# Row-scale products moved from VectorE to GpSimd, the negated mean to ScalarE, and loops with fewer, longer bodies

## The chip, the cores and the metric

One core of a Trainium2 chip. The metric is the device time of one execution, in microseconds, as the median of three runs. Engines are named TensorE (PE in the rows), VectorE (DVE), ScalarE (ACT), GpSimd (POOL) and SyncE (SP, which only issues DMAs here). Each works through its own queue of instructions in order and waits on semaphores.

## The reference, cut to what matters

Two graph layers on 50000 nodes with 256 features and 25000 edges. The first is a graph transformer (two attention layers of width 128), the second a graph convolution:

```
h = relu(layernorm(x));  x = x + L0(h, edges)
h = relu(layernorm(x));  x = x + L1(h, edges)

L0: e0 = h @ W_P + b + W_pos
    twice: e = layernorm(segment_sum(attention * v) + e) * s + b     (nodes without edges: layernorm(e) * s + b)
    out = e @ inv_w + inv_b
L1: H = h / max(|h|, 1e-12);  XW = H @ W_gcn
    z_local = segment_sum(XW[src] * norm) + b_gcn
    z_global = beta / n * (H @ (H.T @ H) @ W_V)
    out = z / max(|z|, 1e-12)  with  z = relu(z_local + z_global)
```

Only a part of the nodes has edges. So each layer is done densely for all nodes as if they had none, and then again for the nodes with edges, whose rows are written over.

## The kernel before

Eight functions run one after another with a barrier between them: `weights`, `rank_edges` (sorts the edges), `dense_embed`, `unpack_lists`, `edge_attention` for layers 1 and 2, `dense_gcn`, `edge_gcn`. In the trace they begin at about 0, 17, 477, 1560, 1570, 2340, 3210 and 3700 us.

**Steps and loops.** Each of the five big stages is a software pipeline over groups: 98 groups of 512 nodes in the dense stages, 49 groups of 512 edges in the edge stages. Every engine has a function `step(s, m)`, which does its part of several groups at once: group s - A of stage part A, group s - B of part B, and so on (the letters are small constants, the lag in steps). `run_steps` (L85) writes the first `lo` steps as straight code, then a hardware loop over steps `lo` to `hi` whose body holds `unroll` steps, then the rest as straight code. Each engine has its own loop and its own branch back. The argument m is the step modulo a buffer count and picks slots when the code is built.

In `dense_embed` the loop runs from step 16 to 96 in bodies of 8, ten bodies and nine turns per engine (SyncE: 16 to 88, nine bodies). `edge_attention` has LO, HI = 13, 45 and `edge_gcn` 12, 44, each with four bodies of 8; `dense_gcn` has 8, 88, ten bodies of 8.

**The dense embedding, by part (lag in steps in brackets).** Load x (SyncE, two steps ahead). A (0): VectorE takes the statistics of x (`st<-xt`, L887). B (1): ScalarE makes `h0` = relu(x - mean) (L1032), TensorE transposes it (L1108), ScalarE copies it out as `hT` (L1057). Z (2): TensorE multiplies by W_P (L1098), VectorE scales and adds the bias to get `e0` (L970) and takes its statistics; GpSimd adds `bias2` to x in place (L862) and writes a column of `e0` (L864). L (3): GpSimd normalises, scales and shifts `e0` to `e1` (L848, L853, L855); SyncE stores `e0` and twice x. M (4): TensorE transposes `e1` (L1089), multiplies by `w2c` (L1116), SyncE stores `e1`. X (5): VectorE makes the new rows `x2` (L960) and their statistics. R (6): ScalarE makes `r` = relu(x2 - mean) (L1042) and the sum of its squares (L1064). H (7): norms and row scales, below. T (8): ScalarE makes `rw` = r * w (L1012), SyncE stores `x2`; one step later TensorE adds to H.T @ H (`ps_hth`, L1079).

**Part H.** For four rows per partition at a time, so on tiles of 128 x 4: VectorE makes `nrm`, its maximum with 1e-12 (L914), `inv` = 1/nrm (L929), then `k` = inv * rstd (L936), `kn` = k * a column of `aux` (L940) and `w` = kn * k (L945), each waiting for the one before. GpSimd copies `k` and another column of `aux` into the row of `x2` (L872, L873) and makes three more products there (L874, L876, L877); this section is the last of its step, behind the `xt` addition.

**Statistics.** At the end of its step VectorE signals `mv_ready` and writes the negated means of all four kinds, `nmean` (L994). ScalarE takes the roots (`std`, L1016 and L1017) at the head of its next step, behind `rw`. VectorE inverts them to `rstd` (L917), for which GpSimd's `n` (L848) waits.

The SyncE queue takes in each step: load x of two groups ahead, store `e0`, store x twice, store `e1`, store `x2`, each behind its own semaphore waits.

Of the kernel before, what the change touches and what calls it, by code (L numbers as in the profile page):

```python
# [655 lines left out]
def dense_embed(nc, c, t):  # L656
# [13 lines left out]
    with ExitStack() as ctx:  # L670
        def sb(name, shape, dt=F32):
            return ctx.enter_context(nc.sbuf_tensor(name, shape, dt))
# [77 lines left out]
        b_ready = sem("b_ready")  # L750
        row_ready = sem("row_ready")
# [26 lines left out]
        def _(sp):  # L778
# [39 lines left out]
            run_steps(sp, step, STEPS, LO, HI - UN, UN)  # L818
# [7 lines left out]
        def _(pool):  # L826
# [8 lines left out]
            def step(s, m):  # L835
# [20 lines left out]

                g, mg = s - Z, m - Z
# [8 lines left out]
                g, mg = s - H, m - H  # L866
                if exists(g):
                    p, n = shape(g)
                    at = (m - 2) % 4
                    row = x2[0:p, mg % 4, 0:n, :]  # L870
                    pace(pool, pool_passed, k_ready, g + 1)
# [3 lines left out]
                    pace(pool, pool_passed, b_ready, g + 1)  # L875
                    pool.tensor_tensor(row[:, :, W + 2], row[:, :, W], row[:, :, W + 4], ALU.mult)  # L876
                    pool.tensor_tensor(row[:, :, W + 3], row[:, :, W + 1], row[:, :, W + 4], ALU.mult).then_inc(row_ready, 1)  # L877

            run_steps(pool, step, STEPS, LO, HI, UN)

        @block.vector
        def _(dve):
# [14 lines left out]
            def step(s, m):  # L897
# [35 lines left out]
                if exists(gh):  # L933
                    need(dve, inv_ready, gh + 1)
                    need(dve, row_ready, gh - 1)
                    dve.tensor_tensor(k[0:ph, hs, 0:nh], inv[0:ph, hs, 0:nh], rstd[0:ph, (m - 2) % 4, SX2, 0:nh],  # L936
                                      ALU.mult).then_inc(k_ready, 1)
                if exists(gh):
                    need(dve, k_ready, gh + 1)
                    dve.tensor_tensor(kn[0:ph, hs, 0:nh], k[0:ph, hs, 0:nh], aux[0:ph, 0, bass.ds(gh * G, nh)],  # L940
                                      ALU.mult).then_inc(kn_ready, 1)
                if exists(gh):
                    need(dve, kn_ready, gh + 1)
                    need(dve, rw_ready, gh - 1)
                    dve.tensor_tensor(w[0:ph, hs, 0:nh], kn[0:ph, hs, 0:nh], k[0:ph, hs, 0:nh], ALU.mult).then_inc(w_ready, 1)  # L945
# [52 lines left out]
            run_steps(dve, step, STEPS - 1, LO, HI, UN)  # L998
# [4 lines left out]
        def _(act):  # L1003
            def step(s, m):
# [63 lines left out]
            run_steps(act, step, STEPS, LO, HI, UN)  # L1068

        @block.tensor  # L1070
        def _(pe):
# [47 lines left out]
            run_steps(pe, step, STEPS + 1, LO, HI, UN)  # L1119
# [101 lines left out]
def edge_attention(nc, c, t, layer):  # L1221
# [11 lines left out]
    UN, LO, HI = 8, 13, 45  # L1233
# [9 lines left out]
    with ExitStack() as ctx:  # L1243
# [83 lines left out]
        def _(sp):  # L1327
# [29 lines left out]
            run_steps(sp, step, EG + SC - 3, LO, HI, UN)  # L1357

        @block.gpsimd
        def _(pool):  # L1360
# [41 lines left out]
            run_steps(pool, step, STEPS, LO, HI, UN)  # L1402
# [4 lines left out]
        def _(dve):  # L1407
# [145 lines left out]
            run_steps(dve, step, END, LO, HI, UN)  # L1553
# [5 lines left out]
        def _(act):  # L1559
# [74 lines left out]
            run_steps(act, step, EG + (H if last else E), LO, HI, UN)  # L1634

        @block.tensor
        def _(pe):
# [75 lines left out]
            run_steps(pe, step, EG + (T if last else C), LO, HI, UN)  # L1713


def dense_gcn(nc, c, t):
# [4 lines left out]
    UN, LO, HI = 8, 8, 88  # L1721
    B, V, M, Z, Q, O = 0, 1, 2, 3, 4, 5
    AHEAD = 2
    with ExitStack() as ctx:
# [40 lines left out]
        def _(sp):  # L1765
# [16 lines left out]
            run_steps(sp, step, NG + 1 + O, LO, HI, UN)  # L1782
# [4 lines left out]
        def _(dve):  # L1787
# [37 lines left out]
            run_steps(dve, step, NG + 1 + O, LO, HI, UN)  # L1825

        @block.scalar
        def _(act):
# [30 lines left out]
            run_steps(act, step, NG + 1 + Q, LO, HI, UN)  # L1859

        @block.tensor
        def _(pe):
# [30 lines left out]
            run_steps(pe, step, NG + 1 + M, LO, HI, UN)  # L1893


def edge_gcn(nc, c, t):
# [7 lines left out]
    UN, LO, HI = 8, 12, 44  # L1904
    B, A, C, V, M, Q, O, SC = 1, 2, 3, 4, 5, 6, 7, 8
    STEPS = EG + SC
    with ExitStack() as ctx:
# [51 lines left out]
        def _(sp):  # L1959
# [29 lines left out]
            run_steps(sp, step, EG + SC - 3, LO, HI, UN)  # L1989

        @block.gpsimd
        def _(pool):
# [35 lines left out]
            run_steps(pool, step, STEPS, LO, HI, UN)  # L2028
# [4 lines left out]
        def _(dve):  # L2033
# [59 lines left out]
            run_steps(dve, step, EG + O, LO, HI, UN)  # L2093

        @block.scalar
        def _(act):
# [47 lines left out]
            run_steps(act, step, EG + Q, LO, HI, UN)  # L2144

        @block.tensor
        def _(pe):
# [39 lines left out]
            run_steps(pe, step, EG + M, LO, HI, UN)  # L2187
# [28 lines left out]
```

## Time and profile before

| | us |
|---|---|
| median of 3 runs | 4506.09 |
| lowest and highest run | 4494.77, 4528.31 |
| the profiled execution, its own time | 4504.4 |
| span of the profiled execution | 4502.5 |

| engine | busy us | share of the span |
|---|---|---|
| PE (TensorE) | 3663.6 | 81% |
| DVE (VectorE) | 3242.6 | 72% |
| POOL (GpSimd) | 2715.5 | 60% |
| ACT (ScalarE) | 2533.8 | 56% |

The shares are means over stages with different limits, so each stage is read by itself. The mean granted TensorE clock is 0.882 of full speed.

### The profile page before, as it was taken

How to read it: one execution, taken by the hardware profiler on the slowest of the kernel's cores; microseconds unless marked ns; L12 is line 12 of the kernel's file. 1: busy time of each engine (PE TensorE's matmuls, PEld its weight loads, DVE VectorE, ACT ScalarE, POOL GpSimd, SP SyncE). 2: the span in 40 equal slices, each digit the busy share in tenths (PEclk: the TensorE clock that was granted, in tenths of full speed). 3: DMA queues.
4: the chain of work that ended last, by engine and by line, in shares of the span. 5: the costliest groups of instructions: out<-in, count | busy, mean ns of one | idle time of the engine just before them, and what ended most of it. 6: DMA issues, size and time to landing. Idle time of an engine off the chain costs nothing. (4 is left out here: it accounts for less than half of the span.)

```text
span 4502.5 us, 77439 instructions
## 1 busy us (share of the span) xinstructions
PE 3663.6 (81%) x17865; PEld 2887.4 (64%) x17865; DVE 3242.6 (72%) x12026; ACT 2533.8 (56%) x7221; POOL 2715.5 (60%) x3451
## 2 busy tenths in 40 slices
PE   7777488788878777777756888988799978999997
PEld 2666377677777655555535666766677765776665
DVE  7999698888888755555545777778588884666564
ACT  0444388778778622222223555555599984655553
POOL 0566487677677577777756777676200007777775
PEclk9999799999999976666657999899899997999998
DMA  1222688778878544444434343333266654333342
GB/s 32 71 75 75 131 283 260 244 245 260 262 240 258 185 130 126 127 128 127 127 99 110 107 117 111 102 110 100 96 221 222 222 196 112 103 109 114 113 117 74
DMA packets 504838, 668.65 MB, mean 149 GB/s; under 512 B 120294, under 2 KB 378912, under 8 KB 504552
## 3 DMA queue, kind: packets, MB, share of 16 engines
q1 hardware_dynamic: 410472, 436.66, 31.3%
q0 software_dynamic: 94080, 229.20, 17.7%
q14 instruction: 231, 1.89, 0.1%
q8 instruction: 55, 0.90, 0.1%
HBM read 330.69 MB, written 356.05 MB: 153 GB/s over the span
## 5 line engine op out<-in xcount | busy, mean ns | idle before, releaser
L1997 POOL DMA_INDIRECT g_src_rows<-x_rows,g_gather_idx x196 | 190.7, 973 | 565.7 <-DMA g_gather_idx<-lists 500.5
L1365 POOL DMA_INDIRECT dst_rows<-embed,gather_idx x392 | 389.6, 994 | 155.1 <-issue 118.9
L1365 POOL DMA_INDIRECT src_rows<-embed,gather_idx x392 | 378.4, 965 | 119.5 <-issue 116.4
L1568 ACT COPY carry<-ps_a 32x136 f32<-32x136 f32 x392 | 104.0, 265 | 606.4 <-PE ps_a L1667 597.9
L1079 PE MATMUL ps_hth<-r,rw 128*128 128x256 f32 x1564 | 357.4, 382 | 1.0 <-ACT rw L1012 0.9
L1879 PE MATMUL n_ps_z<-n_wsum,n_hT 128*128 128x256 f32 x1564 | 354.7, 380 | 0.0
L1116 PE MATMUL ps_x<-w2c,e1T 128*128 128x256 f32 (+1 forms) x782 | 210.0, 416 | 161.3 <-DVE x L960 160.8
L1079 PEld LDWEIGHTS ps_hth<-r,rw 128*128 128x128 f32 x1564 | 301.0, 193 | 44.3 <-ACT rw L1012 1.8
L1665 PE MATMUL ps_a<-vals,same_src 128*128 128x136 f32 x784 | 222.0, 372 | 127.7 <-ACT carry L1568 125.8
L1879 PEld LDWEIGHTS n_ps_z<-n_wsum,n_hT 128*128 128x128 f32 x1564 | 290.3, 191 | 35.8
L848 POOL TENSOR_SCALAR n<-e,nmean,rstd 128x128 f32<-128x128 f32 x391 | 170.3, 453 | 208.5 <-DVE rstd L917 208.3
L1380 POOL DMA_INDIRECT x_rows<-x_new,final_idx x196 | 200.4, 1022 | 138.7 <-DVE x_new L1488 79.9
L1665 PEld LDWEIGHTS ps_a<-vals,same_src 128*128 128x128 f32 x784 | 149.8, 232 | 208.8 <-ACT carry L1568 202.5
L1116 PEld LDWEIGHTS ps_x<-w2c,e1T 128*128 128x128 f32 (+1 forms) x782 | 152.0, 205 | 198.8 <-issue 175.7
L1710 PE MATMUL ps_kv<-qkv,cT 128*128 128x256 f32 x784 | 248.2, 473 | 23.7 <-DVE x_new L1516 23.7
L407 POOL DMA_INDIRECT sorted_pairs<-scatter_pairs,scatter_idx x196 | 196.4, 1002 | 85.9 <-issue 46.1
L2024 POOL DMA_INDIRECT out_dram<-g_o_sb,g_final_idx x196 | 199.1, 1016 | 78.2 <-issue 55.2
L1380 POOL DMA_INDIRECT embed<-src_rows,final_idx x196 | 198.5, 1013 | 77.9 <-issue 58.5
L862 POOL TENSOR_TENSOR xt<-xt,bias 128x1024 f32<-128x1024 f32 x98 | 231.1, 2359 | 22.2 <-ACT h L1032 22.2
L1674 PE MATMUL ps_hth<-r,rw 128*128 128x256 f32 x784 | 239.8, 435 | 4.8 <-DVE rw L1491 4.8
L1667 PE MATMUL ps_a<-carry,carry_to 32*128 32x136 f32 x780 | 240.4, 396 | 0.0
L2090 DVE TENSOR_TENSOR g_zb<-g_ps_z,bg 128x1024 f32<-128x1024 f32 x49 | 60.0, 1225 | 250.4 <-PE g_ps_z L2157 250.4
(251 smaller groups left out, 10909.1 us busy)
## 6 DMA issues: line engine op xcount, KB each, us to landing
embed<-xt SPq DMA_DIRECT2D x194, 528.0 KB
embed<-e SPq DMA_DIRECT2D x194, 264.0 KB, 5.0
x_rows<-x SPq DMA_DIRECT2D x97, 528.0 KB, 5.2
n_x_in<-x_rows SPq DMA_DIRECT2D x97, 528.0 KB
xt<-in_x_dram SPq DMA_DIRECT2D x97, 512.0 KB
out_dram<-n_o_sb SPq DMA_DIRECT2D x97, 512.0 KB, 2.9
keys<-sorted_key_rows SPq DMA_DIRECT2D x98, 256.0 KB, 3.5
krow<-key_rows SPq DMA_DIRECT2D x49, 256.0 KB
```

What stands on the lines that cost most here:

```text
L407: pool.indirect_dma_start(t["SORTED"][:, :], bass.IndirectOffsetOnAxis(idx[:, slot, j:j + 1], 0), pay[:, slot, j, :], None).then_inc(pair_ ...
L862: pool.tensor_tensor(xs, xs, spread(c["bias2"], p, n, W), ALU.add).then_inc(xb_ready, 1)
L1079: o = pe.matmul(ps_hth[:, h, :], rw[0:p, mg % 2, j, h * P:(h + 1) * P], r[0:p, mg % 4, j, :], start=isinstance(g, int) and g == 0 and j == ...
L1116: o = pe.matmul(ps_x[0:p, j, :], e1T[:, mg % 2, j, 0:p], c["w2c"][:, :], start=True, stop=True)
L1365: pool.indirect_dma_start(tile[:, slot, j, :], None, source[:, :], bass.IndirectOffsetOnAxis(idx[:, islot, kind, j:j + 1], 0)).then_inc(lo ...
L1380: pool.indirect_dma_start(t["X2" if last else "E1"][:, :], bass.IndirectOffsetOnAxis(fidx[:, mg % 8, j:j + 1], 0), new, None, bounds_check ...
L1665: o = pe.matmul(ps_a[:, j, 0:VW], S[:, p2, j, :], vals[:, p2, j, :], start=True, stop=first)
L1667: o = pe.matmul(ps_a[:, j, 0:VW], cm[QUAD:, p2, j, :], carry[QUAD:, (j - 1) % ET, :], start=False, stop=True)
L1674: o = pe.matmul(ps_hth[:, h, :], rw[:, mg % 2, j, h * P:(h + 1) * P], r[:, mg % 2, j, :], start=isinstance(g, int) and g == 0 and j == 0 a ...
L1710: o = pe.matmul(ps_kv[:, j, :, :], cT[:, j, :], wt[:, 1:3, :], start=True, stop=True)
L1879: o = pe.matmul(ps_z[0:p, mg % 2, k, :], hT[:, mg % 2, k, i, 0:p], wsum[:, i, :], start=i == 0, stop=i == 1)
L2024: pool.indirect_dma_start(t["out"][:, :], bass.IndirectOffsetOnAxis(fidx[:, mg % 8, j:j + 1], 0), o_sb[:, mg % 4, j, :], None, bounds_chec ...
```

## The change

Three things.

1. In part H of `dense_embed` the products `k`, `kn` and `w` leave VectorE for GpSimd. `k` is written straight into column W of the `x2` row, so the tile `k` and the copy out of it go; `kn` and `w` read it there. GpSimd's whole part H moves from the end of its step to between parts L and Z, ahead of the `xt` addition.
2. `nmean` leaves VectorE for ScalarE, between the waits for `mv_ready` and the roots.
3. In all five staged functions the loop bodies get longer: 40 steps instead of 8 in the two dense stages (two bodies instead of ten; SyncE in `dense_embed` one instead of nine), 16 instead of 8 in the three edge stages (two bodies instead of four). First and last looped step stay.

The diff, cut to its core (the `run_steps` lines are alike for all engines and stages):

```diff
     UN = 8
+    TURN = 40
 ...
-            run_steps(sp, step, STEPS, LO, HI - UN, UN)
+            run_steps(sp, step, STEPS, LO, HI - TURN, TURN)
 ...
(gpsimd, between part L and part Z)
+                g, mg = s - H, m - H
+                if exists(g):
+                    p, n = shape(g)
+                    at, p2 = (m - 2) % 4, mg % 2
+                    row = x2[0:p, mg % 4, 0:n, :]
+                    pace(pool, pool_passed, inv_ready, g + 1)
+                    pool.tensor_tensor(row[:, :, W], inv[0:p, p2, 0:n], rstd[0:p, at, SX2, 0:n], ALU.mult).then_inc(k_ready, 1)
+                    pool.tensor_copy(row[:, :, W + 4], aux[0:p, 1, bass.ds(g * G, n)]).then_inc(dv_ready, 1)
+                    pace(pool, pool_passed, k_ready, g + 1)
+                    pool.tensor_tensor(kn[0:p, p2, 0:n], row[:, :, W], aux[0:p, 0, bass.ds(g * G, n)], ALU.mult).then_inc(kn_ready, 1)
+                    pool.tensor_tensor(row[:, :, W + 1], nmean[0:p, at, SX2, 0:n], row[:, :, W], ALU.mult).then_inc(b_ready, 1)
+                    pace(pool, pool_passed, kn_ready, g + 1)
+                    pace(pool, pool_passed, rw_ready, g - 1)
+                    pool.tensor_tensor(w[0:p, p2, 0:n], kn[0:p, p2, 0:n], row[:, :, W], ALU.mult).then_inc(w_ready, 1)
+                    pace(pool, pool_passed, dv_ready, g + 1)
+                    pace(pool, pool_passed, b_ready, g + 1)
+                    pool.tensor_tensor(row[:, :, W + 2], row[:, :, W], row[:, :, W + 4], ALU.mult)
+                    pool.tensor_tensor(row[:, :, W + 3], row[:, :, W + 1], row[:, :, W + 4], ALU.mult).then_inc(row_ready, 1)
 ...
(gpsimd, the old part H at the end of the step, goes)
-                    pool.tensor_copy(row[:, :, W], k[0:p, mg % 2, 0:n])
-                    pool.tensor_copy(row[:, :, W + 4], aux[0:p, 1, bass.ds(g * G, n)])
-                    pool.tensor_tensor(row[:, :, W + 1], nmean[0:p, at, SX2, 0:n], k[0:p, mg % 2, 0:n], ALU.mult).then_inc(b_ready, 1)
 ...
(vector)
+                    need(dve, k_ready, gh - 1)
                     dve.reciprocal(inv[0:ph, hs, 0:nh], nrm[0:ph, hs, 1, 0:nh]).then_inc(inv_ready, 1)
 ...
-                    dve.tensor_tensor(k[0:ph, hs, 0:nh], inv[0:ph, hs, 0:nh], rstd[0:ph, (m - 2) % 4, SX2, 0:nh],
-                                      ALU.mult).then_inc(k_ready, 1)
-                    dve.tensor_tensor(kn[0:ph, hs, 0:nh], k[0:ph, hs, 0:nh], aux[0:ph, 0, bass.ds(gh * G, nh)],
-                                      ALU.mult).then_inc(kn_ready, 1)
-                    dve.tensor_tensor(w[0:ph, hs, 0:nh], kn[0:ph, hs, 0:nh], k[0:ph, hs, 0:nh], ALU.mult).then_inc(w_ready, 1)
 ...
                     need(dve, mv_ready, s + 1)
-                    need(dve, row_ready, s - 8)
-                    dve.tensor_scalar(nmean[:, par, :, :], mv[:, par, :, :, 0], -1.0, None, ALU.mult).then_inc(nmean_ready, 1)
+                    need(dve, nmean_ready, s - 3)
 ...
(scalar)
                     need(act, mv_ready, s)
+                    need(act, row_ready, s - 8)
+                    need(act, e1_scaled, s - 6)
+                    nc.scalar.mul(nmean[:, before, :, :], mv[:, before, :, :, 0], -1.0).then_inc(nmean_ready, 1)
                     nc.scalar.activation(std[:, before, 0:2, :], mv[:, before, 0:2, :, 1], ACT.Sqrt, bias=c["eps"][:, 0:1])
 ...
(edge_attention, edge_gcn: TURN = 16; dense_gcn: TURN = 40)
-    UN, LO, HI = 8, 13, 45
+    TURN, LO, HI = 16, 13, 45
```

## Rows read from the trace of the kernel before

**Rows 1.** Busy us by stretch: PE, PEld, DVE, ACT, POOL; then PEclk, DMA share, GB/s.

```profile
500.00:1560.00 1060.00, 861.93 (x5083) 766.77 (x5083) 917.16 (x4706) 830.25 (x2455) 752.09 (x1371) 0.95 0.79 249
...
2340.00:3210.00 870.00, 716.45 (x3330) 559.29 (x3330) 607.20 (x2166) 449.52 (x1432) 592.33 (x600) 0.89 0.37 103
3210.00:3700.00 490.00, 449.77 (x2354) 375.20 (x2354) 417.93 (x779) 464.73 (x1369) 0.00 (x0) 0.98 0.61 210
```

**Rows 2.** Waits of the dense embedding: who waited for whom, us, times, longest.

```profile
DVE st L887 <- issue: 68.0, 18, 4.6
```

**Rows 3.** Timeline of VectorE, one step: start us, us, operation [idle before].

```profile
1021.58 1.40 DVE L887 BATCH_NORM_STATS2 st<-xt 128x6 f32<-128x256 f32 x4
...
1023.15 0.24 DVE L917 RECIPROCAL rstd<-std 128x16 f32<-128x16 f32 x1
...
1024.32 0.14 DVE L929 RECIPROCAL inv<-nrm 128x4 f32<-128x4 f32 x1
1024.56 0.37 DVE L936 TENSOR_TENSOR k<-inv,rstd 128x4 f32<-128x4 f32 x1
1025.07 0.28 DVE L940 TENSOR_TENSOR kn<-k,aux 128x4 f32<-128x4 f32 x1
...
1025.52 0.38 DVE L894 BATCH_NORM_AGGREGATE mv<-st 128x2 f32<-128x6 f32 x4
...
1031.16 0.17 DVE L994 TENSOR_SCALAR nmean<-mv 128x16 f32<-128x16 f32 x1
1031.24 1.40 DVE L887 BATCH_NORM_STATS2 st<-xt 128x6 f32<-128x256 f32 x4
```

**Rows 4.** Timeline of VectorE at the first and the ninth turn of its loop.

```profile
718.68 0.75 DVE L887 BATCH_NORM_STATS2 st<-xt 128x6 f32<-128x256 f32 x2 [3.12 <-issue]
723.87 0.75 DVE L887 BATCH_NORM_STATS2 st<-xt 128x6 f32<-128x256 f32 x2 [4.43 <-issue]
...
1405.44 0.75 DVE L887 BATCH_NORM_STATS2 st<-xt 128x6 f32<-128x256 f32 x2 [3.60 <-issue]
```

**Rows 5.** Timeline of GpSimd in the same two steps.

```profile
1030.50 0.21 POOL L864 COPY e<-aux 128x4 f32 x1
...
1031.72 0.19 POOL L844 COPY e<-aux 128x4 f32 x1
1033.28 1.74 POOL L848 TENSOR_SCALAR n<-e,nmean,rstd 128x128 f32<-128x128 f32 x4 [1.36 <-DVE rstd L917]
...
1040.20 0.19 POOL L864 COPY e<-aux 128x4 f32 x1
1040.33 0.19 POOL L872 COPY x<-k 128x4 f32<-128x4 f32 x1
...
1040.59 0.20 POOL L874 TENSOR_TENSOR x<-nmean,k 128x4 f32<-128x4 f32 x1
1040.97 0.21 POOL L876 TENSOR_TENSOR x<-x 128x4 f32<-128x4 f32 x1 [0.18 <-POOL x L874]
```

**Rows 6.** Timeline of ScalarE and of TensorE in the same two steps.

```profile
1036.16 1.01 ACT L1057 COPY hT<-ps_h 128x1024 f32<-128x1024 f32 x1 [0.75 <-PE ps_h L1108]
...
1040.83 0.30 ACT L1016 ACTIVATE std<-mv,eps 128x8 f32<-128x8 f32 x1 [0.45 <-DVE mv L894]
...
1037.28 1.97 PE L1116 MATMUL ps_x<-w2c,e1T 128*128 128x256 f32 x8 [1.15 <-DVE x L960]
```

**Rows 7.** Busy time of four plain steps, columns as in rows 1.

```profile
1021.58:1060.25 38.67, 34.02 (x210) 30.51 (x209) 36.94 (x193) 32.18 (x96) 30.77 (x56) 1.00 0.88 278
```

**Rows 8.** Timeline of GpSimd, attention 1; then waits, attention 2 (two) and dense GCN.

```profile
1968.87 0.98 POOL L1365 DMA_INDIRECT dst_rows<-embed,gather_idx  x1 [0.30 <-issue]
...
POOL x_rows L1380 <- DVE x_new L1488: 43.2, 12, 6.4
...
ACT qs L1574 <- issue: 8.0, 3, 2.8
...
ACT n_z L1836 <- issue: 2.4, 9, 0.3
```

More of the change, by code:

```diff
@@ L864, in step @@
                     pool.tensor_copy(e0[0:p, mg % 4, 0:n, D], aux[0:p, 1, bass.ds(g * G, n)]).then_inc(e0_aux, 1)
[L866 to L871, printed above, removed]
-                    pool.tensor_copy(row[:, :, W], k[0:p, mg % 2, 0:n])
-                    pool.tensor_copy(row[:, :, W + 4], aux[0:p, 1, bass.ds(g * G, n)])
-                    pool.tensor_tensor(row[:, :, W + 1], nmean[0:p, at, SX2, 0:n], k[0:p, mg % 2, 0:n], ALU.mult).then_inc(b_ready, 1)
[L875 to L879, printed above, removed]
+            run_steps(pool, step, STEPS, LO, HI, TURN)
         @block.vector
@@ L1066, in step @@
                     o.then_inc(ss_ready, 1)
-            run_steps(act, step, STEPS, LO, HI, UN)
+            run_steps(act, step, STEPS, LO, HI, TURN)
         @block.tensor
@@ L1117, in step @@
                     o.then_inc(x2_mm, 1)
-            run_steps(pe, step, STEPS + 1, LO, HI, UN)
+            run_steps(pe, step, STEPS + 1, LO, HI, TURN)
 def unpack_lists(nc, c, t):
@@ L1356, in _ @@
             sp.wait_ge(cm_cleared, 1)
-            run_steps(sp, step, EG + SC - 3, LO, HI, UN)
+            run_steps(sp, step, EG + SC - 3, LO, HI, TURN)
         @block.gpsimd
@@ L1400, in step @@
                     gather(rrow, m % 8, table, 0, m % 8, r_loaded)
-            run_steps(pool, step, STEPS, LO, HI, UN)
+            run_steps(pool, step, STEPS, LO, HI, TURN)
             for k in range(4):
@@ L1552, in _ @@
             dve.wait_ge(cleared, 2 if last else 1)
-            run_steps(dve, step, END, LO, HI, UN)
+            run_steps(dve, step, END, LO, HI, TURN)
             if last:
@@ L1633, in _ @@
             act.preload_act_table_set("natural_log_exp_and_others")
-            run_steps(act, step, EG + (H if last else E), LO, HI, UN)
+            run_steps(act, step, EG + (H if last else E), LO, HI, TURN)
         @block.tensor
@@ L1711, in step @@
                     o.then_inc(kv_mm, 1)
-            run_steps(pe, step, EG + (T if last else C), LO, HI, UN)
+            run_steps(pe, step, EG + (T if last else C), LO, HI, TURN)
 def dense_gcn(nc, c, t):
-    UN, LO, HI = 8, 8, 88
+    TURN, LO, HI = 40, 8, 88
     B, V, M, Z, Q, O = 0, 1, 2, 3, 4, 5
@@ L1781, in _ @@
                 load(g, g)
-            run_steps(sp, step, NG + 1 + O, LO, HI, UN)
+            run_steps(sp, step, NG + 1 + O, LO, HI, TURN)
             for k in range(4):
@@ L1823, in step @@
                     o.then_inc(o_ready, 1)
-            run_steps(dve, step, NG + 1 + O, LO, HI, UN)
+            run_steps(dve, step, NG + 1 + O, LO, HI, TURN)
         @block.scalar
@@ L1891, in step @@
                     o.then_inc(h_turned, 1)
-            run_steps(pe, step, NG + 1 + M, LO, HI, UN)
+            run_steps(pe, step, NG + 1 + M, LO, HI, TURN)
 def edge_gcn(nc, c, t):
-    UN, LO, HI = 8, 12, 44
+    TURN, LO, HI = 16, 12, 44
     B, A, C, V, M, Q, O, SC = 1, 2, 3, 4, 5, 6, 7, 8
@@ L1988, in _ @@
             sp.wait_ge(cm_cleared, 1)
-            run_steps(sp, step, EG + SC - 3, LO, HI, UN)
+            run_steps(sp, step, EG + SC - 3, LO, HI, TURN)
         @block.gpsimd
@@ L2092, in _ @@
             dve.memset(cm[QUAD:, :, :, :], 0.0).then_inc(cm_cleared, 1)
-            run_steps(dve, step, EG + O, LO, HI, UN)
+            run_steps(dve, step, EG + O, LO, HI, TURN)
         @block.scalar
@@ L2142, in step @@
                     nc.scalar.activation(nrm[:, p2, :], ss[:, p2, :], ACT.Sqrt).then_inc(nrm_ready, 1)
-            run_steps(act, step, EG + Q, LO, HI, UN)
+            run_steps(act, step, EG + Q, LO, HI, TURN)
         @block.tensor
```

18 lines of the change are left out of this document (5 added, 13 removed).

## Prediction

> **What bounds the kernel now.** I read first the busy table of the stretches, one stretch per stage [rows 1]. The dense embedding is the longest, 1060 us, and its VectorE is busy for 917 of them, with TensorE (862), ScalarE (830), GpSimd (752) and the DMA engines (0.79) not far behind. Then the waits of that stage [rows 2]: its largest idle time on VectorE is 68.0 us in 18 waits of kind "issue", that is, for no other engine. The timeline of one step [rows 3] confirms it: from one `st<-xt` (1021.58) to the next (1031.24) are 9.67 us, the instructions lie end to end, and there is no bracket of idle time, while GpSimd, ScalarE and TensorE each wait for VectorE in the same step [rows 5, 6]. Each step is a VectorE step.
>
> The 18 issue waits come in nine pairs, each behind the last instruction of a loop body. At the first, `st<-xt` stops 3.12 us before its first instruction and 4.43 us in its middle [rows 4]. From this turn (718.68) to the ninth (1405.44) are eight bodies of 8 steps, 85.85 us each; eight plain steps are 77.3. So a turn costs 8.5 us: 7.6 of standing still and 0.9 of steps that come after it more slowly.
>
> The Trainium skill (Runtime: NRT & Kernel Launch, Instruction fetch mechanics) says that a taken branch to code outside a small window of pages waits for a fetch, and that straight code is fetched ahead; the pairs of [rows 4] agree, and the sum would be the same by either.
>
> Who else is close to 9.67? GpSimd idles 1.36 us of its step before `n` [rows 5], so has 8.31 of work. ScalarE idles 0.45 and 0.75 [rows 6] and loses some 0.1 of overlap at each: about 8.3. TensorE idles 1.15, so 8.5. The DMA share in four plain steps is 0.88 at 278 GB/s [rows 7]: 8.5 us of a step. A faster VectorE meets four others at once; that decides the size of the gain.
>
> In the edge stages another engine sets the pace: GpSimd issues twelve indirect transfers per step, 0.98 us each with 0.30 of issue time ahead [rows 8], some 15.4 us per step, one behind another through the turns. Attention 2 loses 43.2 us in 12 waits of GpSimd for `x_new`; ScalarE has 8.0 us of issue waits there in 3 places, the three turns. In the dense GCN ScalarE is busy 464.7 of 490 us [rows 1], and its nine turns cost 2.4 us in all [rows 8].
>
> **Turns removed in the embedding.** The 80 looped steps become 2 bodies of 40: one turn back instead of nine. 8 x 8.5 = -68 us. The remaining turn I leave at 8.5. SP had eight turns and gets none; it issues some 4.6 us of each step, so that is worth nothing.
>
> **VectorE's step.** `k`, `kn` and `w` lie from 1024.56 to 1025.52 [rows 3], 0.96 us, and the wait for `inv` ahead of `k` about 0.11 more (`k` starts 0.24 behind `inv`, of which I leave 0.13 for the aggregate that now follows): 1.07. `nmean` takes 0.08 (1031.16 to 1031.24). New step: 9.67 - 1.15 = 8.52.
>
> **ScalarE's step.** It gains `nmean`, whose nearest row is the 8-element `std`, 0.30 long [rows 6]; neighbours there overlap, so I take 0.2, bounds 0.1 and 0.3. 8.3 + 0.2 = 8.5. It moves ahead of the roots, so `std` and then `rstd` on VectorE come 0.2 later. VectorE reaches `rstd` 1.57 us after `st<-xt` starts [rows 3], and nmean, two roots and the hops take some 0.75: covered while ScalarE is on time. If ScalarE is late by more than 0.8, `rstd` and GpSimd's `n` are late next. ScalarE's `h` no longer waits for another engine's `nmean`.
>
> **GpSimd's step.** Old section from the `e<-aux` copy (1040.20) to the same place after the row products: 1.22 us (1030.50 to 1031.72 in the step before) [rows 5]. Independent small instructions follow each other after 0.13; one that waits for its predecessor starts 0.38 after it (1040.59 to 1040.97). New order: k at 0, copy 0.12, kn 0.38 (waits for k), b 0.52, w 0.76 (waits for kn), row products 0.90 and 1.05, `xt` add 1.20; then the `e<-aux` copy and 0.28 to the next step: 1.48, or +0.26. For the added waits and the indexed column of `aux`, which on VectorE lies in the 0.51 us from `k` to `kn` [rows 3], I take +0.13 of a range from 0 to 0.4. 8.31 + 0.39 = 8.7. The lower bound of the whole term is +0.26; the upper one is all seven instructions in single file, 7 x 0.38 + 0.28 = 2.94 instead of 1.22: a step of 10.0.
>
> The products now stand ahead of the `xt` add (2.3 us) and `e0`'s column. Behind them wait the stores of SP: `row_ready` comes 2.3 earlier, `xb_ready` 1.2 and `e0_aux` 0.3 later. The next user on VectorE is two or three steps on, so nothing is late.
>
> The new chain is rstd, n, scale, add, k, kn, w (GpSimd), rw (ScalarE), nmean, roots, rstd: 0.47 + 1.92 + 1.45 + 1.24 + 0.38 + 0.38 + 0.25 + 1.6 + 0.7 = 8.4 us per lap. It is shorter than GpSimd's own 8.7, but only just; before, `w` was ready on VectorE some 3.5 us earlier in the step.
>
> The Trainium skill (GPSIMD Engine Reference, Engine selection) advises VectorE for elementwise work, since GpSimd is about twice as slow with two inputs. [rows 3, 5] show no such factor at four elements: 0.20 on GpSimd against 0.28 and 0.37 on VectorE. By the rule the three products would take 1.6 us and GpSimd's step be about 9.8, which comes out near the third rival below.
>
> **The period** is the largest: GpSimd 8.7, against 8.52, 8.5, 8.5 and 8.5 (DMA). 0.95 saved in each of about 89 steps (9 to 97, where everything runs; the earlier ones already take less): -85 us. Bounds: 8.52 (-102) and 9.3 (-33).
>
> **Other stages.** Attention 2: two of three turns go. I give a turn a share of the 43.2 us GpSimd waits: 6.5 each, -13. Bounds: 2.7, ScalarE's stall alone (-5), and 11 (-22), where the slower TensorE clock behind a stall is counted too. Attention 1 and edge GCN: GpSimd's issue covers the turns, 0 either way. Dense GCN: 2.4 us go, and one turn of a body five times as long comes. Today ScalarE has some 13 busy instructions per step there (1369 in 103 steps) and its turn costs 0.3; in attention 2 it has 25 (1432 in 56) and its turn stalls 2.5 [rows 8]. Forty steps of 13 are far beyond that, so a stall of 2.5 to 8: +4 net, bounds 0 and +9.
>
> **Sum.** Profiled execution: span 4502.5, its own time 4504.4, 1.7 below the median of 4506.09, which I take as the same. 4504.4 - 68 - 85 - 13 + 4 = 4342 us.
>
> **Rivals.**
> - *The stage meets the DMA engines or several engines at once; period about 9.2.* For: 0.88 busy today, holes that come from SP's waits for `e<-aux` (GpSimd's last instruction still), five resources within 0.2 us of each other. Against: the slots of xt, e0, e1 leave whole steps for a late transfer, x2's some 3 us. Saves 0.47 x 89 = 42: 4385 us.
> - *The longer bodies stall where today's do not.* Bodies of 16 or 40 steps no longer stay in instruction memory; the turn that remains in attention 1, both GCN stages and on TensorE costs 4 to 8 us each, and GpSimd's cover breaks. +25: 4367. A harsher form has long bodies stall inside too, every few steps: about 16 stops of 4 us in the embedding, 4410. Against it: in [rows 2] all 18 stops belong to turns, though the 16 steps of prologue and the first body are as long a piece of fresh code. The skill's page on fetching, named above, speaks for the mild form and against the harsh one.
> - *GpSimd becomes a slower bound.* The section runs in single file, each instruction 0.38 behind the last: a step of 10.0, 0.33 x 89 = +29 instead of -85: 4456. Against: in [rows 5] neighbours that don't depend on each other follow after 0.13. By the skill's rule on GpSimd named above it would be 9.8 and 4439.
> - *The other side:* the same mechanism, from the point where GpSimd's step eats the turns too: 9.67 + (68 + 13 - 4)/89 = 10.5 us. It would need each product to hold GpSimd 0.7 us. At 11.0 it gives 4545. No row has a small GpSimd instruction above 0.38.
>
> **How the numbers follow.** Forecast (period 8.5 to 8.9) 0.55; DMA or a tie of engines 0.23; stalls of the longer code 0.15; GpSimd at about 10 0.05; slower 0.02. The best case is 4504 - 68 - 102 - 22 = 4312 and runs differ by some tens of us among themselves, so the range starts at 4300; its upper end, 4410, takes in the first two rivals. About 1% (45 us) is what a measurement of this kernel can tell from no change. All cases but the last give more than that, though the third only just: faster 0.95, same 0.03, slower 0.02.
>
> **What would show it.** In the embedding: one pair of issue waits in place of nine; plain steps of 8.7 us; GpSimd's idle time before `n` near zero, VectorE with small waits for `rstd` or root. If GpSimd still waits for VectorE, its step was priced too high and the period is 8.5. If the DMA share is above 0.97 and VectorE waits for x2's slot, it is the first rival. If issue waits stand inside a body, the second. GpSimd busy end to end at a step near 10 is the third. In the edge stages GpSimd's pitch of 1.29 us must stay unbroken over the turn.

## The result, and the profile after

| | before | after |
|---|---|---|
| median of the runs compared, us | 4507.18 | 4365.44 |
| their range, us | 4494.77 to 4528.31 | 4352.18 to 4373.28 |
| profiled execution, us | 4504.4 | 4352.18 |

The ratio is 0.9673, with a 95% interval of 0.9634 to 0.9712: 142 us less by the medians. The forecast was 4342 in a range of 4300 to 4410. The profiled execution happens to be the fastest of its kernel, so what follows reads 152 us between the two profiles.

The stages are bounded by the clears of the semaphores between them; the plain step is the median distance between two first instructions of `st<-xt`.

| us | before | after | forecast of the difference | measured |
|---|---|---|---|---|
| dense embedding | 1068.2 | 950.6 | -153 | -117.6 |
| its plain step | 9.67 | 9.08 | -0.97 | -0.59 |
| attention 1 | 798.4 | 798.3 | 0 | -0.1 |
| attention 2 | 851.1 | 822.1 | -13 | -29.0 |
| dense GCN | 487.0 | 485.0 | +4 | -2.0 |
| edge GCN | 796.4 | 791.5 | 0 | -4.9 |

So the total is near the forecast by luck: two errors partly cancel. The embedding gave 35 us less than forecast, attention 2 and the GCN stages gave 27 more.

The busy table of the embedding with its margins, as in [rows 1], then of four plain steps, as in [rows 7] (columns: stretch, us, busy us of PE, PEld, DVE, ACT, POOL, then PEclk, DMA share, GB/s):

```profile
500.00:1450.00 950.00, 849.76 (x5095) 758.68 (x5095) 854.02 (x4322) 833.32 (x2561) 788.02 (x1567) 0.97 0.89 279
843.01:879.64 36.63, 34.07 (x210) 30.58 (x209) 34.89 (x176) 33.91 (x105) 32.21 (x65) 1.00 0.94 295
```

Busy time moved from VectorE (917 to 854) to GpSimd (752 to 788), as the diff says. The shares alone do not show what bounds the step now: in four plain steps VectorE was busy for 36.94 of 38.67 us before and is for 34.89 of 36.63 now, 0.95 both times. The idle brackets do: VectorE had none in a plain step before [rows 3], and now every engine has one, as the next rows show.

The waits of the embedding, as [rows 2], over 500 to 1450 (who waited for whom, us, times, longest):

```profile
ACT rw L1004 <- POOL w L871: 62.8, 92, 3.0
PE ps_x L1111 <- DVE x L954: 55.9, 85, 3.0
POOL n L849 <- DVE rstd L924: 51.4, 95, 8.5
...
DVE nrm L917 <- ACT root L1019: 43.7, 86, 3.6
...
DVE st L894 <- issue: 4.7, 1, 4.7
```

The 68.0 us of issue waits in 18 pieces [rows 2] have become 4.7 in one. In their place stands a ring: ScalarE waits for GpSimd's `w`, VectorE for ScalarE's root, GpSimd for VectorE's `rstd`, each about once per step. Where every engine waits a little for the next, the chain that runs round them may set the period; two experiments below test that. One lap of it begins and ends in the timeline of VectorE (columns as in [rows 3]):

```profile
845.29 0.24 DVE L924 RECIPROCAL rstd<-std 128x16 f32<-128x16 f32 x1
...
853.84 0.36 DVE L917 TENSOR_TENSOR nrm<-root,rstd 128x4 f32<-128x4 f32 x1 [0.24 <-ACT root L1019]
854.23 0.23 DVE L921 TENSOR_SCALAR nrm<-nrm 128x4 f32<-128x4 f32 x1
854.37 0.24 DVE L924 RECIPROCAL rstd<-std 128x16 f32<-128x16 f32 x1
```

In between it runs over GpSimd, whose timeline answers to [rows 5]:

```profile
842.74 2.36 POOL L882 TENSOR_TENSOR xt<-xt,bias 128x1024 f32<-128x1024 f32 x1
...
845.17 0.19 POOL L845 COPY e<-aux 128x4 f32 x1
845.74 1.73 POOL L849 TENSOR_SCALAR n<-e,nmean,rstd 128x128 f32<-128x128 f32 x4 [0.39 <-DVE rstd L924]
847.66 1.27 POOL L854 TENSOR_TENSOR e<-n,ln1s 128x512 f32<-128x512 f32 x1 [0.18 <-POOL n L849]
849.11 1.27 POOL L856 TENSOR_TENSOR e<-e,ln1b 128x512 f32<-128x512 f32 x1 [0.18 <-POOL e L854]
850.33 0.21 POOL L864 TENSOR_TENSOR x<-inv,rstd 128x4 f32<-128x4 f32 x1
...
850.80 0.20 POOL L867 TENSOR_TENSOR kn<-x,aux 128x4 f32<-128x4 f32 x1
...
851.28 0.20 POOL L871 TENSOR_TENSOR w<-kn,x 128x4 f32<-128x4 f32 x1
...
851.82 2.36 POOL L882 TENSOR_TENSOR xt<-xt,bias 128x1024 f32<-128x1024 f32 x1
```

and from `w` over ScalarE back to VectorE:

```profile
851.51 1.71 ACT L1004 ACTIVATE rw<-r,w 128x256 f32<-128x256 f32 x4 [0.61 <-POOL w L871]
853.12 0.20 ACT L1010 ACTIVATE nmean<-mv 128x16 f32<-128x16 f32 x1
...
853.61 0.19 ACT L1019 ACTIVATE root<-ss 128x4 f32<-128x4 f32 x1
```

From `rstd` at 845.29 to `rstd` at 854.37 are 9.08 us, the step. By their brackets GpSimd has 0.39 us to spare in it, VectorE 0.24, ScalarE 0.61 and TensorE 0.85:

```profile
857.92 1.96 PE L1111 MATMUL ps_x<-w2c,e1T 128*128 128x256 f32 x8 [0.85 <-DVE x L954]
```

**The one turn.** The two steps around it on VectorE, from 988.85 to 1014.54, take 25.7 us against 18.2 for two plain ones, 7.5 more:

```profile
988.85 1.41 DVE L894 BATCH_NORM_STATS2 st<-xt 128x6 f32<-128x256 f32 x4
1002.60 1.41 DVE L894 BATCH_NORM_STATS2 st<-xt 128x6 f32<-128x256 f32 x4 [4.69 <-issue]
1014.54 1.40 DVE L894 BATCH_NORM_STATS2 st<-xt 128x6 f32<-128x256 f32 x4
```

**Attention 2**: the waits over the 720 us that answer to those of [rows 8], first GpSimd's for `x_new`, then ScalarE's for issue:

```profile
POOL x_rows L1375 <- DVE x_new L1483: 33.5, 7, 9.6
...
ACT qs L1569 <- issue: 2.9, 1, 2.9
```

Before, they were 43.2 and 8.0. The busy row of the stage by its own bounds, before and then after (the stretch in [rows 1] takes in 27 us of attention 1):

```profile
2367.00:3218.00 851.00, 716.45 (x3330) 559.29 (x3330) 604.77 (x2162) 448.08 (x1428) 579.53 (x588) 0.90 0.37 103
...
2251.00:3073.00 822.00, 697.08 (x3330) 546.66 (x3330) 604.60 (x2162) 447.46 (x1428) 581.13 (x588) 0.92 0.38 107
```

The granted clock rose from 0.90 to 0.92, and TensorE is busy for 19.4 us less with as many matmuls.

**The dense GCN** has one turn. In VectorE's timeline its `n_hT` now shows an issue wait:

```profile
3301.36 1.22 DVE L1795 COPY n_hT<-n_ps_h 128x1024 f32<-128x1024 f32 x1 [1.52 <-issue]
```

and in ScalarE's, whose turn cost 0.3 us nine times before [rows 8], there is a stop of 3.8 us behind it:

```profile
3304.72 1.06 ACT L1831 ACTIVATE n_z<-n_zb 128x1024 f32<-128x1024 f32 x1 [3.83 <-DVE n_zb L1801]
```

### The profile page after: what moved, and what is told of

It reads as the page before. It is cut to its first block and busy times, and to the rows that moved or that the text cites. A ratio compares the mean times of both kernels' runs of the same rounds, so it can differ in the third digit from the quotient of the medians.

```text
span 4350.5 us, 76358 instructions
## 1 busy us (share of the span) xinstructions
PE 3627.5 (83%) x17865; PEld 2866.0 (66%) x17865; DVE 3174.6 (73%) x11629; ACT 2532.6 (58%) x7324; POOL 2754.6 (63%) x3647
## 5 line engine op out<-in xcount | busy, mean ns | idle before, releaser
L1074 PE MATMUL ps_hth<-r,rw 128*128 128x256 f32 x1564 | 357.5, 383 | 6.6 <-ACT rw L1004 6.6
L1111 PE MATMUL ps_x<-w2c,e1T 128*128 128x256 f32 (+1 forms) x782 | 195.4, 394 | 60.5 <-DVE x L954 55.9
L1669 PE MATMUL ps_hth<-r,rw 128*128 128x256 f32 x784 | 228.0, 418 | 3.8 <-DVE rw L1486 3.8
L1705 PEld LDWEIGHTS ps_kv<-qkv,cT 128*128 128x128 f32 x784 | 188.3, 253 | 62.4 <-issue 31.4
L2152 PE MATMUL g_ps_z<-wg,g_both 128*128 128x256 f32 x784 | 225.7, 412 | 3.7 <-issue 2.3
```

Source lines behind the costliest of these rows:

```text
L1074: o = pe.matmul(ps_hth[:, h, :], rw[0:p, mg % 2, j, h * P:(h + 1) * P], r[0:p, mg % 4, j, :], start=isinstance(g, int) and g == 0 and j == ...
L1669: o = pe.matmul(ps_hth[:, h, :], rw[:, mg % 2, j, h * P:(h + 1) * P], r[:, mg % 2, j, :], start=isinstance(g, int) and g == 0 and j == 0 a ...
L1705: o = pe.matmul(ps_kv[:, j, :, :], cT[:, j, :], wt[:, 1:3, :], start=True, stop=True)
L2152: o = pe.matmul(ps_z[:, j, :], both[:, mg % 2, kind, j, i, :], w[:, i, :], start=kind == 0 and i == 0, stop=kind == 1 and i == 1)
```

## The experiments

**Which part gives what.** The kernel after was split in two. The first has the long bodies and the old work on each engine; the second has the moved products and mean, with 8 steps to a body in all five stages, as before.

Of the first, as against after (`k`, `kn` and `w` are taken off GpSimd, `nmean` off ScalarE):

```diff
+                    dve.tensor_tensor(k[0:ph, hs, 0:nh], inv[0:ph, hs, 0:nh], rstd[0:ph, (m - 2) % 4, SX2, 0:nh],
+                                      ALU.mult).then_inc(k_ready, 1)
...
+                    dve.tensor_scalar(nmean[:, par, :, :], mv[:, par, :, :, 0], -1.0, None, ALU.mult).then_inc(nmean_ready, 1)
```

Of the second, as against before:

```diff
+                    pool.tensor_tensor(row[:, :, W], inv[0:p, p2, 0:n], rstd[0:p, at, SX2, 0:n], ALU.mult).then_inc(k_ready, 1)
...
+    TURN = 8
```

> The kernel before with the longer loop bodies in all five staged functions and nothing else; all products and the negated mean stay on VectorE. If gains add up by mechanism: in the dense embedding the plain step stays at 9.67 us, eight turns of 8.5 us go, so that stage is 60 to 68 us shorter; attention 2 is 15 to 30 us shorter (29 in the changed kernel); attention 1 and both GCN stages within 5 us. Total 80 to 95 us below the kernel before (ratio 0.979 to 0.982). If long bodies stall inside, there are issue waits away from the turn and the gain is under 40 us. If the turns' cost is hidden by another engine when VectorE has more work, the embedding gains under 30 us.

> The changed kernel with bodies of 8 steps everywhere again: only the moved products and the moved negated mean remain. Expected if the step and the turns are independent: plain step of the embedding 9.07 us as in the changed kernel, nine pairs of issue waits of about 7.6 us, stage 53 us shorter than before (0.60 x 89), other stages as before; total 45 to 60 us below the kernel before (ratio 0.987 to 0.990). If the longer chain of waits makes a turn dearer (GpSimd and ScalarE can no longer catch up behind it), the gain is under 40 us.

Measured: the loops alone 4424.96 us (ratio 0.9815, 0.9778 to 0.9852), the moves alone 4421.85 (0.9801, 0.9768 to 0.9834). The embedding becomes 1004.3 us with a plain step of 9.66, and 993.7 with one of 9.10. So the loops alone take 63.9 us out of it, near the forecast's 68, and leave the step as it was. The moves alone take 74.5: 0.57 x 89 = 51, and the rest because a turn now costs less. Measured as in the forecast, from the first turn to the ninth, a body of 8 steps takes 78.55 us there, and eight plain ones of 9.10 are 72.8. So a turn costs 5.75, where it cost 8.5 before; nine times 2.75 is 25. The two parts overlap there: apart they sum to 138, together they give 117.6. With the products moved the longer bodies are worth only 43.1 (993.7 less 950.6), near eight times 5.75. Attention 2 is 839.1 with one turn in place of three and 857.1 with the old three (before: 851.1).

**Which resource holds the step at 9.08.** The timeline names the lap. If that is so, taking instructions that do no work for the lap out of its way must shorten the step, though no engine gets less to do. In the order of VectorE `rstd` now comes ahead of `nrm` and its maximum:

```diff
+                if measured(s - 1):
+                    need(dve, std_ready, s)
+                    dve.reciprocal(rstd[:, before, :, :], std[:, before, :, :]).then_inc(rstd_ready, 1)
...
-                if measured(s - 1):
-                    need(dve, std_ready, s)
-                    dve.reciprocal(rstd[:, before, :, :], std[:, before, :, :]).then_inc(rstd_ready, 1)
```

> The changed kernel with one edit on VectorE in the dense embedding: the reciprocal that makes rstd stands ahead of the two instructions that make nrm, instead of behind them. Theory of the lap (rstd, n, scale, add, k, kn, w, rw, negated mean, roots, nrm, maximum, rstd: 9.08 us): the root's wait, nrm and the maximum leave the lap, 0.6 to 0.7 us of it, so it falls to about 8.4 and the step goes to GpSimd's own 8.7 (9.08 less the 0.39 it idles); 0.35 x 89 = 30 us faster than the changed kernel, about 4335 us. Rival, the DMA engines are the bound (they are busy for 0.9 of the stage): the step stays at 9.07 and the total at that of the changed kernel. Rival, GpSimd's own step is already the bound: no change either, with its idle time before n merely gone elsewhere.

Measured: 4330.48 us, ratio 0.9614 (0.9586 to 0.9641). The plain step is 8.69 and the embedding 912.3 us, 38.3 less than after. GpSimd's timeline has lost its idle time before `n`:

```profile
839.65 1.74 POOL L849 TENSOR_SCALAR n<-e,nmean,rstd 128x128 f32<-128x128 f32 x4
...
848.37 1.75 POOL L849 TENSOR_SCALAR n<-e,nmean,rstd 128x128 f32<-128x128 f32 x4
```

and the busy row of plain steps has the DMA engines busy throughout:

```profile
843.00:956.00 113.00, 110.50 (x676) 99.26 (x676) 111.33 (x572) 109.98 (x338) 104.23 (x208) 1.00 1.00 308
```

`n` to `n` are 8.72 us here, and GpSimd's only brackets are short ones behind its own work. A DMA share of 1.00 is what the first rival asked for, so which of the two holds 8.69 had to be told apart. The next kernel is the same, but writes the columns of `x` to one embedding table in each step in place of two; the other table gets them as zeros in a pass of its own ahead of the stage (162.6 us, not part of the comparison), so the values of that table differ. (Without that pass the columns hold no numbers, and a kernel without it gave no result.)

```diff
-                    for table in (t["E0"], t["E1"]):
+                    for table in (t["E0"],):
```

> The kernel with rstd first, with one of the two stores of x per group left out in the dense embedding; a new stage ahead of it fills those columns of the second table with zeros (so that they hold numbers), which costs some 200 us elsewhere and makes the total useless: only the embedding stage is compared. The DMA engines move a fifth less there, GpSimd does the same. If GpSimd's own 8.69 us bound the step, it stays at 8.69 within 0.05 and the DMA share falls from 1.00 to about 0.8. If the DMA engines are the bound, the step falls to about 8.5, VectorE's own.

Measured: the step is 8.70 and the embedding 912.1 us (one run; whole kernel 4493.65 with the extra pass). The DMA share in the busy row of plain steps has fallen to 0.78:

```profile
1100.00:1300.00 200.00, 192.36 (x1167) 171.75 (x1166) 194.54 (x992) 191.37 (x586) 181.44 (x362) 1.00 0.78 246
```

A fifth of the traffic less changes nothing, so a share of 1.00 at 308 GB/s did not make a limit by itself. What is left at 8.7 is GpSimd's own work, or VectorE's: in the kernel with `rstd` first VectorE too has steps of 8.68 without a bracket (881.43 to 890.11). But it has others of 8.40 without one:

```profile
846.60 1.41 DVE L894 BATCH_NORM_STATS2 st<-xt 128x6 f32<-128x256 f32 x4
...
855.00 1.40 DVE L894 BATCH_NORM_STATS2 st<-xt 128x6 f32<-128x256 f32 x4
```

In the longer ones `nrm` takes 0.28 us instead of 0.10 and ends with GpSimd's addition (883.23 against 883.22), which is a wait for GpSimd that shows no bracket (last section). In its plain steps GpSimd waits for no other engine, so it sets the pace. The kernel with `rstd` first and no turns, below, agrees: there `kn` follows `k` sooner by 0.09, and the step is 8.62.

**The lap made longer.** The same instructions, but the products behind the `xt` addition, where the row copies stood before:

```diff
+                    pool.tensor_tensor(xs, xs, spread(c["bias2"], p, n, W), ALU.add).then_inc(xb_ready, 1)
...
-                    pool.tensor_tensor(xs, xs, spread(c["bias2"], p, n, W), ALU.add).then_inc(xb_ready, 1)
```

> The changed kernel with GpSimd's section of row products put back to the end of its step, behind the addition to xt and the column of e0, where it stood before the change. GpSimd has exactly the same work. Theory of the lap: the addition (2.30 us) and the copy (0.13) now lie in the lap between the add and k, so the step grows from 9.07 to 11.5 us and the embedding by 2.4 x 89 = 215 us: total near 4580, slower than the kernel before. Rivals of a full engine (GpSimd's own work, the DMA engines): the step stays within 0.2 us of 9.07 and the total within 20 us of the changed kernel.

Measured: 4553.59 us (one run; before 4507.33 beside it), embedding 1145.0, plain step 11.28. GpSimd has the same work and now idles 2.52 us ahead of every `n`:

```profile
843.34 1.74 POOL L849 TENSOR_SCALAR n<-e,nmean,rstd 128x128 f32<-128x128 f32 x4 [2.52 <-DVE rstd L924]
...
847.96 2.36 POOL L863 TENSOR_TENSOR xt<-xt,bias 128x1024 f32<-128x1024 f32 x1
...
850.40 0.20 POOL L873 TENSOR_TENSOR x<-inv,rstd 128x4 f32<-128x4 f32 x1
...
854.92 1.31 POOL L849 TENSOR_SCALAR n<-e,nmean,rstd 128x128 f32<-128x128 f32 x3 [2.52 <-DVE rstd L924]
```

The addition's 2.4 us went into the lap and came out as 2.2 of step; `nrm`, which no longer meets it, takes 0.16 us again instead of 0.36. The lap decides, not the load, and in this order the change would have been a loss.

**What a turn and long code cost.** Every body that loops was written out once (80 steps in the embedding and the dense GCN, 32 in the edge stages), so there is no turn at all:

```diff
-    TURN = 40
+    TURN = 80
```

> The changed kernel with all looped steps of each staged function in one body (80 steps in the dense stages, 32 in the edge stages), so no engine branches back anywhere. If the turns cost what they stop: the embedding loses its last turn, 7.5 us shorter than 950.6; attention 2 loses 4 to 10 us against a changed kernel with as many stretches at half TensorE clock; dense GCN 3 to 5 us less (VectorE and ScalarE stop there once), the other two within 3 us. Total 10 to 20 us below the changed kernel. If straight code of this length is dearer to fetch than it saves, issue waits stand in the middle of bodies and the total is not below the changed kernel.

Measured: 4352.88 us, ratio 0.9656 (0.9615 to 0.9696), which overlaps that of after. The embedding is 936.4, 14.2 less where 7.5 was expected: its one turn makes 7.5 of it, and the rest is a plain step of 9.00 in place of 9.08. The dense GCN is 481.1 (3.9 less), attention 1 801.8, attention 2 839.1, which gained nothing, the edge GCN 792.6. In the embedding's straight code no issue wait of VectorE, ScalarE or GpSimd is longer than 0.4 us, and no turn in attention 1 or the edge GCN was worth anything. With `rstd` first as well:

> Both edits on the changed kernel: rstd ahead of nrm on VectorE, and one body per stage. If they add: 35 us from the first and 10 to 20 us from the second, about 4315 us, the fastest of all. If the embedding's step of 8.69 is set by the DMA engines (share 1.00 there), the turn was time in which they caught up, and the last turn's 7 us are not gained in that stage.

Measured: 4306.95 us, ratio 0.9558 (0.952 to 0.9595). Embedding 901.8, plain step 8.62, dense GCN 482.2. It is faster than both kernels of the comparison, and the fastest here. The shorter step of both kernels without turns stands between `k` and `kn` on GpSimd, 0.38 us where the looped kernels have 0.47:

```profile
852.94 0.21 POOL L864 TENSOR_TENSOR x<-inv,rstd 128x4 f32<-128x4 f32 x1
...
853.32 0.20 POOL L867 TENSOR_TENSOR kn<-x,aux 128x4 f32<-128x4 f32 x1
```

In the changed kernel itself the steps outside its loop have 0.38 us there too. `kn` reads a column of `aux` whose place is worked out from the step in a loop and is fixed in straight code. That is the likely reason; it was not tested alone.

**How much of attention 2 is chance.** The changed kernel once more:

> The changed kernel once more, with nothing edited. It shows how much attention 2 varies between executions of the same code: profiles so far have 822 to 857 us there with 3 to 10 stretches of half TensorE clock. If its 29 us of gain came from the turns alone, the stage is again within 5 us of 822. If part of it was chance, it lies between 825 and 840 with 5 to 7 such stretches, and the total of the profiled execution is nearer 4365 than 4352.

Measured: 4366.55 us, ratio 0.9698 (0.9661 to 0.9735). Its profile has 950.9 us in the embedding, as before it, but 829.5 in attention 2 against 822.1. Over all profiles that stage took 851.1 and 857.1 with three turns, 822.1 to 840.4 (mean 833.7, eight profiles) with one, and 829.3 and 839.1 with none. So two turns less are worth some 20 us, the third nothing that these runs show, and 29 is partly the luck of one execution. TensorE's busy time goes with that luck. The kernel with the loops alone, also with one turn, has 839.1 us in this stage:

```profile
2303.30:3142.40 839.10, 714.25 (x3330) 557.62 (x3330) 603.34 (x2162) 447.50 (x1428) 581.07 (x588) 0.90 0.36 105
```

At a granted clock of 0.90 its TensorE is busy for 17.2 us more than in after at 0.92, and the stage is 17.0 longer. Whether the lower clock makes the stage longer or a stall brings both is not shown.

**The mean back on VectorE.** The forecast priced this edit at 0.08 us of VectorE's step. Undone alone:

```diff
+                    dve.tensor_scalar(nmean[:, par, :, :], mv[:, par, :, :, 0], -1.0, None, ALU.mult).then_inc(nmean_ready, 1)
-                    nc.scalar.mul(nmean[:, before, :, :], mv[:, before, :, :, 0], -1.0).then_inc(nmean_ready, 1)
```

> The changed kernel with the negated mean back on VectorE, the three products still on GpSimd. In the theory of the lap the negated mean is a link of it: from the end of rw to the first root it takes 0.10 us on ScalarE. Put back, the lap is 0.10 shorter and VectorE's step 0.08 longer (8.6, still under it): step 8.97, the total 9 us below the changed kernel, so this part of the change cost a little. If instead VectorE or the DMA engines set the step, it stays at 9.07 or grows by 0.08.

That expectation fell. Measured: 4480.87 us (ratio 0.9942, 0.9924 to 0.9961), 115 more than after; embedding 1061.6, step 10.4. Four fifths of the gain of the whole change are gone through one instruction of 128x16. VectorE's timeline:

```profile
854.33 0.62 DVE L901 BATCH_NORM_AGGREGATE mv<-st 128x2 f32<-128x6 f32 x8
854.98 2.11 DVE L988 TENSOR_SCALAR nmean<-mv 128x16 f32<-128x16 f32 x1
857.00 1.39 DVE L894 BATCH_NORM_STATS2 st<-xt 128x6 f32<-128x256 f32 x4
```

GpSimd's at the same time:

```profile
854.71 2.35 POOL L882 TENSOR_TENSOR xt<-xt,bias 128x1024 f32<-128x1024 f32 x1
```

The tile's line in this kernel (count, then ns least/median/most):

```profile
L988 DVE TENSOR_SCALAR nmean<-mv x103: 174/2102/2390, 510.9 to 1538.1; 128x16 f32<-128x16 f32 x103
```

and in the kernel before:

```profile
L994 DVE TENSOR_SCALAR nmean<-mv x73: 174/175/254, 628.3 to 1392.0; 128x16 f32<-128x16 f32 x73
```

`nmean` takes 2.1 us where it took 0.17, and it ends at 857.09, with GpSimd's addition (857.06). To tell whether the addition holds it or only stands beside it, the addition alone was cut to the first column of `xt`; the values of `x` lack the bias elsewhere.

```diff
-                    pool.tensor_tensor(xs, xs, spread(c["bias2"], p, n, W), ALU.add).then_inc(xb_ready, 1)
+                    pool.tensor_tensor(xs[:, :, 0:1], xs[:, :, 0:1], spread(c["bias2"][:, 0:1], p, n, 1), ALU.add).then_inc(xb_ready, 1)
```

> The kernel with the negated mean back on VectorE and the products on GpSimd, in which the negated mean took 2.11 us instead of 0.17 and ended with GpSimd's addition to xt each time; here that addition covers one column of 256 only (the bias of the others is left out, so the numbers differ). Theory of a path that both engines share: the negated mean falls back to about 0.2 us, and with 2 us less on VectorE and 2.2 us less on GpSimd the step falls from 10.4 to about 8.6, VectorE's own. If the negated mean is slow for another reason (its place behind two waits, its strided input), it stays at about 2 us and the step at 10.4.

Measured: 4338.6 us (one run), embedding 914.3, step 8.72, and the tile's line has `nmean` short again:

```profile
L988 DVE TENSOR_SCALAR nmean<-mv x103: 174/175/597, 510.0 to 1389.7; 128x16 f32<-128x16 f32 x103
```

So the long addition holds it. The 8.72 is not VectorE's own step, as expected, but the lap again: VectorE still waits for the root in most steps, and the lap of 9.08 less 0.22 for a free `nrm` and 0.11 for the mean that left ScalarE is 8.75. In the kernel before, `nmean` ran behind that addition and met no such thing: it stood at 1031.16, and the copy that follows the addition on GpSimd already at 1030.50 [rows 3, 5].

## Why the forecast held in its total, and where it failed

- **Turns of the embedding, -68.** Confirmed for the old order of work: 4.7 us of issue waits in place of 68.0, -63.9 by the loops alone, 7.5 us for the turn that is left. But the sum adds it to the gain of the step as if they were independent, and with the products moved the same turns were worth 43.1. The Trainium skill (Runtime: NRT & Kernel Launch, Instruction fetch mechanics) has a taken branch wait for a fetch and straight code streamed ahead; the kernel with no turns agrees: in 80 steps of the embedding written out, no issue wait of VectorE, ScalarE or GpSimd is longer than 0.4 us.
- **VectorE's step, 8.52.** Held to about 0.1: of the 9.08 in after, 0.24 is idle at the root and 0.22 is the stretching of `nrm` (last section), which leaves 8.62 at most, and with `rstd` first a free step measured 8.40.
- **GpSimd's step, 8.7.** Confirmed to 0.01: 9.08 less the 0.39 that it idles, and 8.69 where it is the bound. The seven small instructions take 1.49 from `k` to the addition; the forecast had 1.20 there and 0.13 of allowance, and the rest of the step came 0.16 shorter. Of the allowance 0.09 went where it was expected, ahead of `kn` in looped steps. The comparison with 0.28 and 0.37 us on VectorE took values that were themselves stretched (last section); left alone, such an instruction takes 0.16 there.
- **The lap, 8.4, "shorter than GpSimd's own 8.7, but only just".** This is the step that failed. It measures 9.08 and is the bound. Term by term: 0.45 + 1.92 + 1.45 + 1.22 from `rstd` to `k`, forecast 5.08, measured 5.04; `k` to `kn` to `w` 0.95 for 0.76; `w` to `rw` 0.23 for 0.25; `rw` to `nmean` 1.61 for 1.6; `nmean` to `rstd` 1.25 for 0.7. The last one holds most of it: on VectorE `nrm` and its maximum stand ahead of `rstd` and wait for the last root, 0.53 us from `nrm` to `rstd`, and the forecast had counted only ScalarE's part and a hop. Taking those 0.53 out gave back 0.39 us per step and no more, since GpSimd's 8.7 comes next.
- **The period.** -85 was forecast, 0.59 x 89 = -53 came. The profile's test in the forecast ("if GpSimd still waits for VectorE, its step was priced too high") pointed to the wrong cause: it does wait, its step was priced right, and the lap was priced too low.
- **The mean on ScalarE.** Its cost there was 0.11 us until the next instruction starts, near the lower bound of the 0.2 that was forecast. What the forecast had not seen is its price on VectorE in the new order of GpSimd: some 1.3 us of step, or 111 us of the stage.
- **Attention 2, -13.** Mechanism right, size too small: about -20 over all profiles, near its bound of -22. The wait for `x_new` fell by 9.7 us in the stretch of [rows 8]; TensorE's busy time in the whole stage fell by 19.4, and why its clock rose is open.
- **Dense GCN, +4, bounds 0 and +9.** Missed, -2.0. The stage took 487.0 and 486.9 us with nine turns, 484.9 to 486.9 (mean 485.8, eight profiles) with one, and 481.1 and 482.2 with none. So the turn that came costs some 4 us, inside the 2.5 to 8 of the forecast, and the nine that went cost some 5, not the 2.4 read from ScalarE's issue waits, which is the term that was too small.
- **Attention 1 and edge GCN, 0.** Attention 1 as forecast; the edge GCN measured -4.9, which two profiles of the same kernel (791.5 and 798.7) don't tell from nothing.
- **Rivals.** The first (about 9.2) had nearly the right period and the wrong cause: the DMA share is 0.94 in after, the kernel with `rstd` first moves the same bytes in a step of 8.69, and there a fifth less traffic changes nothing. Its other form, several engines at once, is nearer, but it is the length of their chain that counts and not their load. The others fell: no issue wait of VectorE, ScalarE or GpSimd above 0.5 us inside a body of the embedding, and small GpSimd instructions 0.14 to 0.48 apart, seven of them in 1.49 us and not in the 2.66 of single file. The mechanism that would have put the result on the other side was none of those named. It is the order on GpSimd: with the products behind the addition, the step is 11.28 and the kernel slower than before.

## What to carry to other kernels

When work moves from one engine to another, walk the chain once around with every instruction that stands in order ahead of each hop, not only the ones that pass the value on: two short instructions of VectorE ahead of `rstd` cost 35 us here, and swapping them gave it back. Look also at what a moved long instruction of GpSimd now lies beside on VectorE. And price a loop's turn by the kernel without turns where it can be built: in the dense GCN the idle brackets showed about half.

## What the runs showed of the hardware

**A short VectorE instruction can be held for as long as a GpSimd addition runs.** `nmean` (one source, 128x16, f32) took 2.11 us beside the addition of 2.35 and 0.17 without it. Of the 75 in the tile's window from 620 to 1400 us, 70 began beside the addition, and each ended 0.03 to 0.04 us behind its end. In after, `nrm` and its maximum meet the end of the same addition. The tile's lines in after:

```profile
L917 DVE TENSOR_TENSOR nrm<-root,rstd x85: 145/361/651, 626.3 to 1398.3; 128x4 f32<-128x4 f32 x85
L921 DVE TENSOR_SCALAR nrm<-nrm x85: 170/229/232, 627.0 to 1398.6; 128x4 f32<-128x4 f32 x85
```

and in the kernel with `nmean` on VectorE, where they lie behind it:

```profile
L917 DVE TENSOR_TENSOR nrm<-root,rstd x75: 136/140/498, 629.2 to 1399.6; 128x4 f32<-128x4 f32 x75
L921 DVE TENSOR_SCALAR nrm<-nrm x75: 169/169/172, 629.4 to 1399.8; 128x4 f32<-128x4 f32 x75
```

Of the 85 `nrm` of after, 83 began beside the addition, and each ended 0.02 to 0.03 us behind its end: in the lap shown above at 854.20, and the addition at 854.18. That is 0.22 us of the lap (0.39 from `nrm` to the maximum in place of 0.17), part of the 0.53. The kernel before had such holds too, at GpSimd's `n` instead of its addition. `k` and `kn` lay beside it and took 0.37 and 0.28 us [rows 3]; `kn` ended with it at 1025.35, and `w`, just behind, took 0.16:

```profile
1023.61 1.74 POOL L848 TENSOR_SCALAR n<-e,nmean,rstd 128x128 f32<-128x128 f32 x4 [1.45 <-DVE rstd L917]
...
1025.39 0.16 DVE L945 TENSOR_TENSOR w<-kn,k 128x4 f32<-128x4 f32 x1
```

So some 0.3 us of what left VectorE with the products was time in which it was held. `BATCH_NORM_STATS2` and the reciprocals show nothing of the kind: four of `st<-xt` took 1.41 us beside the addition in after and 1.39 behind it at 857.00 above, and `rstd` 0.25 beside it where it comes first and 0.24 behind it. The Trainium skill (GPSIMD Engine Reference, Specifications) says that GpSimd's interfaces to SBUF are shared with VectorE, and that VectorE's instructions with two SBUF inputs or in a two-port mode contend for them. The rows above agree for `nrm`, which has two inputs; that the one-source `nmean` runs in such a mode is the reading that fits, and no run here shows the mode itself.

**A DMA share of 1.00 need not be a bound.** At 308 GB/s and a share of 1.00 the step was 8.69; at 246 GB/s and 0.78 it was 8.70.

**Open:** why `kn` or `w` on GpSimd now and then starts 0.4 us late with an issue wait (nothing on that engine loops there), and what lowers TensorE's granted clock in attention 2 more in one execution than in another.
